# The opening of a fused cross-attention and feed-forward kernel: load order, query bound, fillers

## What was changed

The two loads of x move from ScalarE's queue to SyncE's, behind the context and the key weights; the identity moves ahead of the query weights. ScalarE takes the absolute values for the query bound, and TensorE sums them in three products instead of one; VectorE's chain for the scale is shorter by two small operations. `value` comes directly after `key`, queries 2 and 3 ahead of the first `max`, `bias1` after it. The fp16 parts of queries 2 and 3 are made on GpSimd, the second group of keys is placed by ScalarE. There are 20 fillers at the head, 6 after `colsum`, 8 inside `source` between its two halves, 6 before `key` and 8 before the first `query`. The constants of the last layers (`mlp_constants`) are computed by VectorE first of all; the order of the later work on all engines is another one in many places.

```diff
-WARM, WARM_SOURCE = 14, 10
+WARM, WARM_COLSUM, WARM_SOURCE, WARM_KEY, WARM_QUERY = 20, 6, 8, 6, 8
...
-        (("warm", WARM_SOURCE), None), (("colsum",), 4), (("source",), 6), (("key",), 7), (("qbound",), 5), (("query", 0), 0), (("ktop",), 4), (("query", 1), 1),
-        (("bias1",), 3), (("select_key", 0), 5), (("select_key", 1), 4), (("select", 0, 0), 6), (("query", 2), 2), (("select", 0, 1), 7), (("select", 0, 2), 6),
-        (("max", 0, 0, 0), 0), (("max", 0, 0, 1), 1), (("query", 3), 3), (("max", 0, 1, 0), 0), (("max", 0, 1, 1), 1), (("select", 0, 3), 7), (("select", 0, 4), 6),
-        (("value",), 2), (("max", 0, 2, 0), 0), (("select", 0, 5), 7), (("max", 0, 2, 1), 1), (("w1m", 0), 3), (("max", 0, 3, 0), 0), (("max", 0, 3, 1), 1),
+        (("colsum",), 4), (("warm", WARM_COLSUM), None), (("source",), 6), (("warm", WARM_KEY), None), (("key",), 7), (("value",), 2), (("qbound",), 5), (("ktop",), 4), (("warm", WARM_QUERY), None), (("query", 0), 0),
+        (("query", 1), 2), (("select_key", 0), 4), (("query", 2), 3), (("select", 0, 0), 6), (("select", 0, 1), 7), (("select_key", 1), 5), (("query", 3), 2),
+        (("max", 0, 0, 0), 0), (("max", 0, 0, 1), 1), (("w1m", 0), 3), (("select", 0, 2), 6), (("max", 0, 1, 0), 0), (("select", 0, 3), 7), (("max", 0, 1, 1), 1),
+        (("bias1",), 3), (("max", 0, 2, 0), 0), (("max", 0, 2, 1), 1), (("w1m", 1), 2), (("select", 0, 4), 6), (("max", 0, 3, 0), 0), (("max", 0, 3, 1), 1),
...
             sp.dma_start(BKR[:], bk.unsqueeze(0)).then_inc(wk_in, 16)
+            sp.dma_start(XA[:, 0, :], rows(x)[:, 0, :]).then_inc(x_in[0], 16)
+            sp.dma_start(EYE[:], eye).then_inc(eye_in, 16)
+            sp.dma_start(XA[:, 1, :], rows(x)[:, 1, :]).then_inc(x_in[1], 16)
             sp.dma_start(WQ, wq_t).then_inc(wq_in, 16)
-            sp.dma_start(EYE[:], eye).then_inc(eye_in, 16)
...
             act.dma_start(VEC[:], vectors).then_inc(vectors_in, 16)
-            for c in range(CH):
-                act.dma_start(XA[:, c, :], rows(x)[:, c, :]).then_inc(x_in[c], 16)
...
             def qbound():
-                pe.wait_ge(q_unit, 2)
-                mm(to[:, 0:D + CH], ONES[:], WQABS).then_inc(done, 1)
+                pe.wait_ge(q_bounds, 2)
+                for c in range(CH):
+                    mm(to[:, 0:D], ONES[:], WQABS[:, c], c == 0, c == CH - 1)
+                mm(to[:, D:D + CH], ONES[:], BQABS).then_inc(done, 1)
...
             def source():
                 for c in range(CH):
+                    if c:
+                        warm(WARM_SOURCE)
                     pe.wait_ge(ctxt_in[c], 16)
...
             def maxima(h, p, i):
-                if h == p == i == 0:
-                    for g in range(GROUPS):
-                        wait_read(pe, "select_key", g)
+                if h == i == 0 and p % GP == 0:
+                    wait_read(pe, "select_key", p // GP)
...
+            def query_bounds():                      # ScalarE
+                act.wait_ge(vectors_in, 16)
+                nc.scalar.activation(BQABS, BQV, ACT.Abs, scale=1 / XN_BOUND).then_inc(q_bounds, 1)
+                act.wait_ge(wq_in, 16)
+                nc.scalar.activation(flat(WQABS), flat(WQ), ACT.Abs).then_inc(q_bounds, 1)
...
+            def query_parts(u):                      # GpSimd, for u = 2 and 3
+                h, g = divmod(u, GROUPS)
+                wait_read(pool, "query", u)
+                nc.gpsimd.tensor_copy(QHL[:, 0, g, half_of(h)], QF[:, u, :]).then_inc(later_high, 1)
+                pool.wait_ge(later_high, u - 1)
+                nc.gpsimd.tensor_tensor(QHL[:, 1, g, half_of(h)], QF[:, u, :], QHL[:, 0, g, half_of(h)], ALU.subtract).then_inc(later_low, 1)
```

More of the change, by code:

```diff
@@ L63, in pe_order @@
-        (("value",), 2), (("max", 0, 2, 0), 0), (("select", 0, 5), 7), (("max", 0, 2, 1), 1), (("w1m", 0), 3), (("max", 0, 3, 0), 0), (("max", 0, 3, 1), 1),
-        (("select", 0, 6), 6), (("w1m", 1), 2), (("max", 0, 4, 0), 0), (("select", 0, 7), 7), (("max", 0, 4, 1), 1), (("ctx_exp", 0, 0), 2), (("max", 0, 5, 0), 0),
-        (("ctx_exp", 0, 1), 3), (("max", 0, 5, 1), 1), (("w1_sum",), 5), (("turn", 0), 4), (("max", 0, 6, 0), 0), (("ctx_exp", 1, 0), 3), (("max", 0, 6, 1), 1),
-        (("ctx_exp", 1, 1), 2), (("max", 0, 7, 0), 0), (("select", 1, 0), 6), (("max", 0, 7, 1), 1), (("kv", 0), 2), (("select", 1, 1), 7), (("select", 1, 2), 6),
@@ L67, in pe_order @@
[L67 to L70, removed]
@@ L71, in pe_order @@
-        (("kv", 1), 3), (("max", 1, 4, 1), 1), (("max", 1, 5, 0), 0), (("score", 0, 5, 0), 2), (("score", 0, 5, 1), 3), (("select", 1, 7), 7), (("max", 1, 5, 1), 1),
-        (("turn", 2), 4), (("max", 1, 6, 0), 0), (("score", 0, 6, 0), 2), (("score", 0, 6, 1), 3), (("max", 1, 6, 1), 1), (("message", 0), 4), (("score", 0, 7, 0), 2),
-        (("max", 1, 7, 0), 0), (("score", 0, 7, 1), 3), (("layer1", 0, 0), 6), (("score", 1, 0, 0), 2), (("score", 1, 0, 1), 3), (("sum", 1), 5), (("max", 1, 7, 1), 1),
@@ L74, in pe_order @@
[L74 to L85, removed]
@@ new lines, in pe_order @@
+        (("max", 0, 0, 0), 0), (("max", 0, 0, 1), 1), (("w1m", 0), 3), (("select", 0, 2), 6), (("max", 0, 1, 0), 0), (("select", 0, 3), 7), (("max", 0, 1, 1), 1),
+        (("bias1",), 3), (("max", 0, 2, 0), 0), (("max", 0, 2, 1), 1), (("w1m", 1), 2), (("select", 0, 4), 6), (("max", 0, 3, 0), 0), (("max", 0, 3, 1), 1),
+        (("select", 0, 5), 7), (("ctx_exp", 0, 0), 2), (("max", 0, 4, 0), 0), (("ctx_exp", 0, 1), 3), (("max", 0, 4, 1), 1), (("select", 0, 6), 6), (("turn", 0), 4),
+        (("max", 0, 5, 0), 0), (("select", 0, 7), 7), (("max", 0, 5, 1), 1), (("ctx_exp", 1, 0), 3), (("max", 0, 6, 0), 0), (("ctx_exp", 1, 1), 2), (("w1_sum",), 5),
@@ new lines, in pe_order @@
+        (("max", 0, 6, 1), 1), (("select", 1, 0), 6), (("max", 0, 7, 0), 0), (("kv", 0), 2), (("max", 0, 7, 1), 1), (("select", 1, 1), 7), (("kv", 1), 3),
+        (("turn", 1), 5), (("score", 0, 0, 0), 2), (("max", 1, 0, 0), 0), (("score", 0, 0, 1), 3), (("max", 1, 0, 1), 1), (("select", 1, 2), 6),
+        (("score", 0, 1, 0), 2), (("max", 1, 1, 0), 0), (("score", 0, 1, 1), 3), (("max", 1, 1, 1), 1), (("select", 1, 3), 7), (("score", 0, 2, 0), 2),
+        (("max", 1, 2, 0), 0), (("score", 0, 2, 1), 3), (("select", 1, 4), 6), (("max", 1, 2, 1), 1), (("score", 0, 3, 0), 2), (("select", 1, 5), 7),
@@ new lines, in pe_order @@
+        (("max", 1, 3, 0), 0), (("score", 0, 3, 1), 3), (("max", 1, 3, 1), 1), (("score", 0, 4, 0), 2), (("select", 1, 6), 6), (("score", 0, 4, 1), 3),
+        (("select", 1, 7), 7), (("max", 1, 4, 0), 0), (("score", 0, 5, 0), 2), (("max", 1, 4, 1), 1), (("score", 0, 5, 1), 3), (("sum", 0), 5), (("turn", 2), 4),
+        (("max", 1, 5, 0), 0), (("score", 0, 6, 0), 2), (("score", 0, 6, 1), 3), (("layer1", 0, 0), 6), (("score", 0, 7, 0), 2), (("max", 1, 5, 1), 1),
+        (("max", 1, 6, 0), 0), (("score", 0, 7, 1), 3), (("message", 0), 4), (("sum", 1), 5), (("score", 1, 0, 0), 2), (("score", 1, 0, 1), 3), (("message", 1), 4),
@@ new lines, in pe_order @@
+        (("score", 1, 1, 0), 2), (("score", 1, 1, 1), 3), (("max", 1, 6, 1), 1), (("layer1", 0, 1), 7), (("max", 1, 7, 0), 0), (("score", 1, 2, 0), 2),
+        (("score", 1, 2, 1), 3), (("layer1_message", 0, 0), None), (("score", 1, 3, 0), 2), (("max", 1, 7, 1), 1), (("score", 1, 3, 1), 3),
+        (("layer1_message", 0, 1), None), (("turn", 3), 1), (("sum", 2), 5), (("message", 2), 4), (("layer1", 0, 2), 6), (("layer1_message", 0, 2), None),
+        (("w_sums", IDENTITY_OF), 0), (("score", 1, 4, 0), 2), (("score", 1, 4, 1), 3), (("layer1", 0, 3), 7), (("score", 1, 5, 0), 2), (("score", 1, 5, 1), 3),
@@ new lines, in pe_order @@
+        (("layer1_message", 0, 3), None), (("score", 1, 6, 0), 2), (("score", 1, 6, 1), 3), (("layer1", 1, 0), 6), (("score", 1, 7, 0), 2), (("score", 1, 7, 1), 3),
+        (("layer1", 1, 1), 7), (("sum", 3), 5), (("message", 3), 4), (("w_sums", GATE_OF), 1), (("layer2", 0, 0), 0), (("layer1_message", 1, 0), None),
+        (("layer1_message", 1, 1), None), (("w_sums", UP_OF), 0), (("layer1", 1, 2), 6), (("layer1_message", 1, 2), None), (("layer1", 1, 3), 7),
+        (("layer1_message", 1, 3), None), (("layer2", 1, 0), 1), (("layer2", 0, 1), 0), (("layer2", 1, 1), 1), (("xt", 0, 0), 0), (("w_sums", DOWN_OF), 7),
@@ new lines, in pe_order @@
+        (("xt", 0, 1), 1), (("identity", 0, 0), 2), (("identity_rest", 0, 0), None), (("identity", 0, 1), 3), (("xt", 1, 0), 0), (("identity_rest", 0, 1), None),
+        (("xt", 1, 1), 1), (("identity", 1, 0), 4), (("attend", 0, 0), 6), (("attend", 0, 1), 7), (("attend", 0, 2), 0), (("identity_rest", 1, 0), None),
+        (("back", 0, 0), 1), (("back", 0, 1), 2), (("identity", 1, 1), 5), (("identity_rest", 1, 1), None), (("keep_warm", KEEP_WARM), None), (("attend", 1, 0), 6),
+        (("attend", 1, 1), 7), (("attend", 1, 2), 0), (("gate_t", 0, 0), 3), (("gate_t", 0, 1), 4), (("back", 1, 0), 1), (("back", 1, 1), 2), (("gate", 0), 5),
@@ L88, in pe_order @@
```

(228 more changed lines are left out.)

2 lines of the change are left out of this document (removed).

## The program it belongs to

```python
x = x + tanh(g_xattn[0]) * L0_xattn(_layernorm(x), ctx, ...)   # the part the change is in
x = x + tanh(g_ffn[0])   * (_layernorm(x) @ identity.T)
x = x + tanh(g_xattn[1]) * L1_xattn(_layernorm(x), ctx, ctx)
x = x + tanh(g_ffn[1])   * L1_ffn(_layernorm(x), ...)          # int8-style quantized SwiGLU

def _L0_xattn_ref(x, source, ...):                  # D=256, N=1024, 16 heads of 16, K=128
    q = conv1(x, to_q_w, to_q_b)                    # 256x256 by 256x1024
    k = conv1(source, to_k_w, to_k_b); v = k
    k = jnp.einsum('bdm,mk->bdk', k, proj_k)        # 1024 positions down to 128
    v = jnp.einsum('bdm,mk->bdk', v, proj_k)
    scores = jnp.einsum('bdhn,bdhk->bhnk', qh, kh) / DH ** 0.5
    prob = jax.nn.softmax(scores, axis=-1)
    msg = jnp.einsum('bhnk,bdhk->bdhn', prob, vh)
    h = conv1(concat([x, conv1(msg, merge_w, merge_b)]), mlp_w1, mlp_b1)
    return conv1(relu(batchnorm(h)), mlp_w2, mlp_b2)
```

## Where the time went without the edit

| | before |
|---|---|
| time, median of 3 (range) | 192.15 us (191.5 to 193.37) |
| the profiled execution's own time | 193.43 us |
| its slowest span (core 2), clock | 191.6 us, 0.969 |
| its fastest span (core 4), clock | 185.6 us, 0.997 |
| the other six spans | 185.9 to 189.1 us, clocks 0.987 to 0.997 |
| busy on core 2: TensorE, VectorE, ScalarE, GpSimd | 176.3, 152.1, 105.3, 29.0 us |
| idle of TensorE on core 2 from 32 to 102 us | 0.29 us |
| VectorE on core 2 for one query's fp16 parts | 0.42 + 0.69 us |
| VectorE's copy of one group of keys (two halves together) | 1.51 us |
| VectorE's bound on the query weights | 0.68 us |

### Profiler output for the unedited kernel

How to read it: one execution, slowest core, us unless ns; L and a number is a source line. 1 busy time by engine, 2 the same in 40 slices (tenths; PEclk the granted TensorE clock), 3 DMA queues, 4 the chain that set the end, 5 groups by cost and what they waited for, 6 DMA issues and landing times. The chain is left out here.

```text
span 191.6 us, 2648 instructions; the slowest of 8 cores (185.6 to 191.6 us)
## 1 busy us (share of the span) xinstructions
PE 176.3 (92%) x936; PEld 98.2 (51%) x936; DVE 152.1 (79%) x286; ACT 105.3 (55%) x148; POOL 29.0 (15%) x35
## 2 busy tenths in 40 slices
PE   7968999999999999999999999899999597789881
PEld 7957656557745433344334544445574584345330
DVE  0026459998799979487999999899889989998884
ACT  2002324887895878898981993463600384575110
POOL 4001007700501040030020000110102332700000
PEclk9996579999999999999999999999999999999998
DMA  4999999200154709969209100000000000000033
GB/s 119 287 248 331 270 143 164 114 2 3 41 186 143 300 7 299 405 186 319 105 7 392 42 2 0 0 0 0 0 3 0 0 3 0 0 0 2 0 112 112
DMA packets 6703, 20.84 MB, mean 109 GB/s; under 512 B 737, under 2 KB 1058, under 8 KB 6690
## 3 DMA queue, kind: packets, MB, share of 16 engines
q0 software_dynamic: 2976, 11.53, 17.2%
q1 hardware_dynamic: 3282, 8.06, 16.2%
q10 hardware_dynamic: 432, 1.07, 1.9%
HBM read 19.55 MB, written 1.05 MB: 107 GB/s over the span
## 5 line engine op out<-in xcount | busy, mean ns | idle before, releaser
L637 ACT ACTIVATE BIG<-bank,SCALE 128x512 f32<-128x512 f32 x32 | 20.2, 688 | 5.9 <-PE bank L291 5.9
L1028 DVE TENSOR_REDUCE NMAX<-bank 128x4 f32<-128x512 f32 x32 | 20.6, 684 | 1.5 <-PE bank L291 1.4
L291 PE MATMUL bank<-EARLY,XN 128*128 128x512 f16 x96 | 21.5, 379 | 0.1
L291 PE MATMUL bank<-BIG 128*128 128x256 f16 (+1 forms) x96 | 19.2, 310 | 0.0
L1048 DVE RECIPROCAL SUMS<-bank 128x512 f32<-128x512 f32 x4 | 13.4, 3354 | 4.6 <-PE bank L291 4.6
L291 PE MATMUL bank<-BIG,QT_RAW 128*128 128x512 f16 x64 | 14.5, 379 | 2.3 <-ACT QT_RAW L695 2.3
L291 PE MATMUL bank<-MSG,W1M 128*128 128x512 f32 x32 | 14.9, 592 | 0.0
L291 PEld LDWEIGHTS bank<-EARLY,XN 128*128 128x128 f16 x96 | 9.3, 98 | 10.5 <-issue 0.3
L291 PEld LDWEIGHTS bank<-BIG 128*128 128x128 f16 x96 | 8.6, 97 | 11.7 <-issue 4.9
L291 PE MATMUL bank<-H,W2T 128*128 128x512 f32 x32 | 14.2, 595 | 0.0
L900 DVE BATCH_NORM_STATS2 ST<-XA 128x6 f32<-128x512 f32 x4 | 2.6, 686 | 13.4 <-DMA XA<-in_x 13.4
(11 more groups left out here) (204 smaller groups left out, 340.8 us busy)
## 6 DMA issues: line engine op xcount, KB each, us to landing
EARLY<-in_ident_t POOLq DMA_DIRECT2D x2, 2048.0 KB, 9.8
BIG<-in_wu_t POOLq DMA_DIRECT2D x2, 1024.0 KB, 7.2
BIG<-in_wd_t POOLq DMA_DIRECT2D x2, 1024.0 KB, 6.5
XA<-in_x ACTq DMA_DIRECT2D x2, 512.0 KB, 10.8
EARLY<-in_ctx_t SPq DMA_DIRECT2D x2, 512.0 KB, 10.5
EARLY<-in_ctx_in SPq DMA_DIRECT2D x1, 1024.0 KB, 17.5
QT_RAW<-in_wg_t POOLq DMA_DIRECT2D x1, 1024.0 KB, 12.1
EXPS_MORE<-in_wg_t POOLq DMA_DIRECT2D x1, 1024.0 KB, 14.1
```

The source lines that it names most:

```text
L291: return nc.tensor.matmul(dst, l, r, start=first, stop=last, **kw)
L637: nc.scalar.activation(PT[:, z % 2, p % GP, e, :], src[:], ACT.Exp, scale=SCALE[:]).then_inc(done, 1)
L1028: nc.vector.tensor_reduce(NMAX[:, t:t + 2, 2 * p:2 * p + 2], src[:].rearrange("p (t e k) -> p t e k", t=2, k=LAND), AX_X, ALU.max, negate= ...
```

## Expected

TensorE's list was taken as the bound: first max at 34.3 us plus 158.1 behind it, less 2.4 and 0.5, gives 189.5 us of span; 1.8 more as run time gives 191.3, lowered to 190.8 us, range 187.2 to 194.0.

## Timing with the edit

The edit cost 1.9% of the run time.

The changed kernel takes 195.43 us (median of 4 executions, 194.91 to 197.09), the kernel before 192.37 us (4 executions, 191.5 to 193.37). The ratio is 1.0188 with a 95% interval of 1.0126 to 1.0249: slower by 1.9%, and clear of noise. The forecast was 190.8 us.

A forecast was written before the change was run, and what follows sets the result against it.

The forecast's parts named there:

- The opening: TensorE up to the first max: 24 more fillers add 5.6 us, first query about 25 us, first max about 34.3.
- the credit for work that is gone behind the first max: Behind the first max, TensorE has net 1.2 us less and VectorE about 2.6 less; 2.4 us was subtracted.
- the new order of the tail: Late work in the kernel, reordered: claimed to save 0.5 us of span.
- The sum: Span on all cores: 34.3 + 158.1 - 2.4 - 0.5 = 189.5 us.
- the last lowering: At the end of the forecast, run time cut from 191.3 to 190.8 us for better landing of the loads.
- about 2.6 us less: VectorE's work remaining behind the first max, claimed to shrink by about 2.6 us.
- 158.1 us follow the first max on both: From first max to end, claimed 158.1 us on cores 2 and 4, whose spans were 191.6 and 185.6 us.
- Fast cores lose, the slowest gains: Whole span by core: all reach 189.5 us, against 185.6 on core 4 and 191.6 on core 2 before.
- All cores alike: Whole span: every core claimed to take the same 189.5 us, with the first max at about 34.3 us.
- The slower side: Whole kernel: fillers delay every core, nothing behind the first max comes back, 196.2 us; chance 0.15 of over 1% slower.
- a late x: Opening loads: x arriving late in the single queue adds 2 us, counted only in the slower alternative of 196.2 us.

The follow-up runs named there:

- the changed kernel's three variants: The changed kernel with 24 head fillers and none in the pauses (mean span 187.9 us), with ScalarE's two row sums later (192.6), and with both edits (188.2).

## Looking back

### Why the prediction was wrong

The main cause of the loss is the 28 fillers in the pauses. TensorE's list is fixed, so a filler costs its time wherever the next real product could have started. The 28 take 6.35 us. The pauses in the kernel before were shorter: six of its eight cores waited for the context, 0.8 to 3.0 us each, two not at all, and 0.52 us lay idle before `key`. With the new order of the loads and no filler in the pauses one core of eight waited for it, 1.1 us. With the 28 taken out and all else of the change kept, the ratio to the kernel before fell from 1.0279 (1.0203 to 1.0355) to 1.0029 (0.9986 to 1.0072); the same placing of the fillers, put alone into the kernel before, gave 1.0236 (1.0137 to 1.0335).

Point by point:

- The opening was priced rightly. The forecast had 0.23 us a filler, the first query at about 25 us and the first max at about 34.3 us with no wait or clock fall; the trace shows 0.23 us, 25.22 and 33.96 us on core 2, one of the two slowest.
- The step that failed is the credit for work that is gone behind the first max: "I let 1.2 to 2.6 us of that count, and 0.5 for the new order of the tail". The sum took 2.4 and 0.5, 2.9 us together. Core 2, with no late fall of the clock in either kernel, has 159.1 us behind its first max, 1.0 more than before; the mean over the eight cores fell from 159.0 to 158.6, and the best cores have 157.5, 0.6 less than the 158.1 of the sum. On the profiled execution the miss adds up: 190.8, with 2.9 for the credit, 1.0 for the longer rest, 0.5 for the last lowering and 0.3 off for the first max, is 194.9, and 194.96 was measured.
- Where the credit went can be read in part, on the cores that keep the full clock throughout the rest. From the first max to the end of the last exponential they needed 60.8 to 61.2 us before; now it is 59.8 to 60.1 where ScalarE waits under 2 us for the identity weights, so about 1 us of the credit came, and 61.5 on core 2, where it waits 3.1 us. From there to the end they needed 97.2 to 97.3 us before and 97.6 to 98.0 now: the new order of the tail gave nothing and took 0.3 to 0.8. The later orders differ, so some work may have crossed that mark, and no run takes them apart. Of VectorE's "about 2.6 us less" the rows give two queries' parts, 2 x 1.11 = 2.2 us; its waits for TensorE in row maxima and sums rose from 6.0 to 8.3 us in the same stretch.
- "158.1 us follow the first max on both" held for the two cores that it was read from, and was no rule. Other cores of the kernel before need up to 160.1 us (core 5: first max at 28.9, span 189.0). Four of them (0, 3, 5 and 7) fall to the half clock at some 150 us and need 159.5 to 160.1 us; the four that do not need 158.1 to 158.5. Cores 3, 4 and 6 of the changed kernel fall too, as core 4 does here behind a stretch with TensorE almost idle (columns: window, busy times, clock):

```profile
152.00:154.00 2.00, 0.20 (x2) 0.23 (x3) 1.99 (x3) 1.16 (x2) 1.12 (x1) 1.00 0.00 0
154.00:156.00 2.00, 2.00 (x16) 2.00 (x16) 1.50 (x6) 1.60 (x2) 1.02 (x1) 0.79 0.00 0
156.00:158.00 2.00, 2.00 (x11) 2.00 (x11) 1.91 (x4) 0.69 (x1) 0.00 (x0) 0.50 0.00 0
```

- "Fast cores lose, the slowest gains" is half right: all eight cores lost, 1.1 to 7.5 us (core 4 went from 185.6 to 193.1), and the slowest span rose by 1.5 us. The sum compared the changed kernel with the slowest core of a slow execution: core 2 had a clock of 0.969 and 191.6 us, with a fall to 0.50 from 19.2 to 24 us, in an execution of 193.43 us, where the four timed ones of the result have a median of 192.37. On another chip the slowest core of the kernel before had 187.8 to 190.3 us at full clock. Nor is it shown that the fillers cure the fall. The changed kernel without them in the pauses showed no fall in the opening on any of eight cores, with its 20 or with 24 fillers at the head, and seven of the eight cores of the kernel before had none either.
- "All cores alike" at 189.5 us came out as 190.1 to 193.1. Some of the spread goes with the late fall of the clock on cores 3, 4 and 6, and some with a wait of ScalarE for the identity weights, 0.5 to 3.5 us on six cores, whose first row sum now stands ahead of an exponential. Putting these sums later evened out the time from the first max to the last exponential (60.7 to 60.9 us) but gained nothing in the mean span (192.6 us against 192.2), so this wait is no main cause.
- The last lowering, 0.5 us "for better landing of the loads", had no row behind it, and nothing came of it: the run time lies 1.9 us above the slowest span, where it was 1.8.
- The slower side was named with its mechanism, fillers that delay every core and nothing that comes back, and it was given too small a chance, 0.15. That its 196.2 us came so near the 195.43 measured is in part luck: its 2 us for a late x did not happen, and without them it says 194.2.

The rest of the rebuild (load order, bound on ScalarE and TensorE, earlier value and queries, GpSimd, later orders) is worth nothing measurable as a whole: 1.0029, interval across 1, at the lowered clock. At full clock there are only single cores to go by: the changed kernel with 24 fillers at the head and none in the pauses had a mean span of 187.9 us (12 cores), against 186.9 for the kernel before on that chip, so it may cost a little. Which of its parts help and which hurt was not taken apart.

### What to carry to other kernels

A filler in a fixed TensorE list is free only while the next real instruction is still waiting for its data. Where that wait ends differs from core to core and from execution to execution, so count the fillers anew after each change that moves the loads, and time the kernel without them first. Before summing with "the slowest core", look whether it is slow by a rare event or by the program: read the same milestone (here the first max) on every core. Work taken from an engine that waits for another one can turn into longer waits, so credit it only as far as the engine that sets the pace gets shorter.

### What the runs showed of the hardware

On two of the chips TensorE's granted clock fell to 0.81 from about 100 us, behind long stretches of dense products, and stayed near it to the end; spans grew by some 11 us (198.3 against 187.2 us, means of 82 and 21 cores of the kernel before on the second chip). The Trainium skill, "TensorE: Matmul & The Clock Gate", Part 1, names a peak-current limiter that grants 13/16 of the clock; 0.81 agrees. It also says that the whole die is held to it; here two cores of a die had 0.81 while two others of it had 1.00, in the same stretch, so the measurement decides. Nearly always both cores of a pair (0 and 1, 2 and 3, and so on) had it; in one execution of the kernel before core 2 had a mean clock of 1.000 and core 3 of 0.963. On the first of the two chips the lowered clock met 4 of 56 cores of the kernel before, 8 of 56 with the fillers in it, and 24 to 38 of 48 of the changed kernel's three variants; what in the changed kernel draws it was not found.

VectorE's short operations took longer while GpSimd worked beside them: on core 2 of the changed kernel the low query part took 1.53 us at 36.04 us, beside a GpSimd subtraction from 35.70 for 1.32 us, and 0.69 us at 28.42 when GpSimd was idle. Cores 0 and 4 show the same two times within 0.01 us. Only the trace says so; no run was made for it.

```profile
28.42 0.69 DVE L920 TENSOR_TENSOR QHL<-H,QHL 128x512 f16<-128x512 f32 x1
...
35.70 1.32 POOL L1388 TENSOR_TENSOR QHL<-H,QHL 128x512 f16<-128x512 f32 x1
36.04 1.53 DVE L920 TENSOR_TENSOR QHL<-H,QHL 128x512 f16<-128x512 f32 x1
```
